# An embedding tower's tail: layer 2's bias on VectorE, GpSimd's rests dropped in two tiles, and a new order of steps

## The chip, the core and the metric

The kernel runs on one core of a Trainium2 chip. Its engines are TensorE (PE; its weight loads are shown as PEld), VectorE (DVE), ScalarE (ACT), GpSimd (POOL) and SyncE (SP). The metric is the device time in microseconds of one execution.

## What is computed

A recommendation tower over a batch of 512. For each example, 26 rows of 128 floats are looked up in 26 tables, joined with the dense row into 27 features, and all 351 products of pairs are taken; three dense layers follow.

```python
e = stack([tbl_k[ids[:, k]] for k in range(26)], axis=1)      # 512 x 26 x 128
c = concatenate([dense[:, None, :], e], axis=1)               # 512 x 27 x 128
g = einsum('bfd,bgd->bfg', c, c)[:, iu, ju]                   # 351 pairs, upper triangle
h = concatenate([dense, g, dense], axis=1)                    # 512 x 607
h = maximum(h @ W_top1 + b_top1, 0)                           # 512 x 512
h = maximum(h @ W_top2 + b_top2, 0)                           # 512 x 256
y = h @ W_top3                                                # 512 x 1
```

## The kernel before

The batch is cut into four tiles of 128 examples. Every engine has its own instruction stream; all of them walk the same list, STEPS, written out by plan_steps, and each does its own part of a step. Order on an engine is therefore the order of this list, and semaphores do the rest.

**Rows.** Eleven small tables are read by one-hot products: SP loads the whole table, ScalarE and VectorE split it into a high and a low part ("cast", "low") and mark the one-hot matrix ("mark"), and PE multiplies ("onehot", L669). PE also broadcasts the ids to all partitions ("bcast", L652) into two regions of the Gram banks, one for VectorE and, for the first two tables, one for ScalarE. The other fifteen tables are gathered by GpSimd with indirect DMAs (L380), tile by tile in four groups of 4, 4, 4 and 3 tables. After each group GpSimd clears a small tile, rest, and waits for it (L385). Tiles 0 to 2 are gathered into gath; tile 3 goes into the space of table. PE turns each gathered group with transposes ("group", L679) into a PSUM bank, and ScalarE or VectorE copies it into xT (L526, L530, L613). take(n) puts the next n groups into the list; GROUP_BEHIND says after which one-hot tables a group is turned early. These early groups use the last two Gram banks, all others a ring of four banks.

**Gram stage.** Per tile, PE computes the pair products in four units ("gram", L694, 32 records each, one PSUM bank each). ScalarE copies a unit into stage (L493), VectorE overlays two masked copies (L571, L574), and both move the result into pairs ("moves", L502 and L584).

**Dense layers.** "head" is layer 1's product with the dense row (L709), "layer1" the product with the pairs (L720), evicted with bias and relu by ScalarE (L512) and VectorE (L594) into h1T. "layer2" is a product of one row of ones with the bias row b2_row (L730) and four blocks of products (L735); VectorE then takes relu, the product with w3 and the sum over the 256 columns in one instruction (L603). "turn" transposes y, and SP stores it.

plan_banks gives each step its bank and the step that must have been evicted first. The list after the one-hot tables is this:

```python
    steps += gram(0, 0) + take(1) + gram(0, 1) + take(1) + gram(0, 2) + gram(0, 3) + [("sum",)]
    steps += moves(0) + grams(1)
    steps += moves(1) + layer1(0) + take(4) + [("layer2", 0)] + grams(2)
    steps += take(2) + moves(2) + layer1(1) + take(1) + [("layer2", 1)] + layer1(2) + take(1)
    steps += [("group_rest", *steps[-1][1:])] + grams(3) + moves(3)
    return steps + [("layer2", 2)] + last_layer1(3) + [("layer2", 3), ("turn",)]
```

Of the kernel before, what the change touches and what calls it, by code (L numbers as in the profile page):

```python
# [31 lines left out]
P = 128  # L32
# [28 lines left out]
GROUP_BEHIND = {1: 1, 3: 1, 5: 1, 7: 1, 8: 1, 9: 1}  # L61
# [8 lines left out]
REST = 256  # L70
LATE_TILE = TILES - 1
PARTS_OF_H1 = [[(0, 1), (2, 3)]] * (TILES - 1) + [[(0, 1), (2,), (3,)]]
# [41 lines left out]
def plan_steps():  # L114
# [28 lines left out]
    def gram(t, u):  # L143
        return [("gram", t, u)]

# [9 lines left out]
    def last_layer1(t):  # L155
        parts = range(len(PARTS_OF_H1[t]))
        return [("head", t, part) for part in parts] + [("layer1", t, part) for part in parts]
# [40 lines left out]

def plan_banks():

    bank_of, ring = {}, 0
    for s in USES:
# [6 lines left out]
    for s in USES:  # L209
# [14 lines left out]
def build(nc, dense_t, dense_qj_t, masks, ids_cols, ids_rows, tables, w_pairs, w_dense_a, w_dense_b, b1, w2, b2, w3, out):  # L224
    ctx = ExitStack()
    with ctx:
# [31 lines left out]
        b2_row = sb("b2_row", [1, H2])  # L258
        ones = sb("ones", [1, P])
        w3_bc = sb("w3_bc", [P, H2])  # L260
        h1T = sb("h1T", [P, 2, H1 // P, P])
        h2w = sb("h2w", [P, H2])
# [10 lines left out]
        bcast_full = sem("bcast_full")  # L273
# [30 lines left out]
        ones_ready = sem("ones_ready")  # L304
        y_turned = sem("y_turned")
# [10 lines left out]
        def bank_at(s):  # L316

            where, n = BANK_OF[s]
            if where == "ring":
                return bank[n // 2][:, n % 2, :]  # L320
            return gram[EARLY_REGION][:, n, :]

        @block.sync
        def _(sp):
# [30 lines left out]
            sp.dma_start(b2_row[:], b2).then_inc(b2_loaded, 16)  # L355
# [6 lines left out]
        def _(pool):  # L362
# [11 lines left out]
            for t in range(TILES):  # L374
# [3 lines left out]
                for g, group in enumerate(GROUPS):  # L378
# [6 lines left out]
                    nc.gpsimd.memset(rest[:], 0.0).then_inc(rested, 1)  # L385
                    pool.wait_ge(rested, len(GROUPS) * t + g + 1)
# [65 lines left out]
        def _(act):  # L452
# [4 lines left out]
            for s in STEPS:  # L457
# [9 lines left out]
                elif s[0] == "mark":  # L467
                    _, i, half = s
                    if half == 0:
                        if i < SCALAR_SPREADS:  # L470
                            act.wait_ge(bcast_full, i + 1)
# [62 lines left out]
        def _(dve):  # L534
# [7 lines left out]
            for s in STEPS:  # L542
# [9 lines left out]
                elif s[0] == "mark":  # L552
                    _, i, half = s
                    if half == 0:
                        dve.wait_ge(bcast_full, i + 1)
# [242 lines left out]
```

## Time and profile before

| | before |
|---|---|
| time, median of 3 runs | 139.5 us (139.14 to 139.61) |
| time of the profiled execution | 139.87 us |
| its span | 138.1 us |
| PE busy | 110.5 us (80%) |
| PE weight loads busy | 90.0 us (65%) |
| DVE busy | 75.5 us (55%) |
| ACT busy | 71.0 us (51%) |
| POOL busy | 68.4 us (50%) |

Busy times are those of one profiled execution, in its span. The time of an execution is a little longer than its span. Each engine's share is an average over stages that differ much, so the page's forty slices, the timeline and the chain of waits say more than the shares.

### The profile page before, as it was taken

Reading aid. Unit: us, or ns where it says so; the run is one execution under the profiler, and the core shown is the slowest. Engines: PE = TensorE matmul, PEld = TensorE weight load, DVE = VectorE, ACT = ScalarE, POOL = GpSimd, SP = SyncE. Lnnn points to the kernel's source line nnn. Section 1 sums busy time; section 2 is a strip of 40 time slices with the busy share of each in tenths; the row PEclk is TensorE's granted clock in tenths of the full one; section 3 lists DMA queues with packets and bytes.
Section 4 is the critical chain, followed back from the end, with each engine's and each line's share of the span. In section 5 each row is a group of like instructions: output and inputs, shape, how many; then the busy total and the mean of one; then the engine's idle time right before and its main releaser. Section 6 shows DMA issues by size and latency. Waiting matters only on the chain.

```text
span 138.1 us, 2414 instructions
## 1 busy us (share of the span) xinstructions
PE 110.5 (80%) x948; PEld 90.0 (65%) x948; DVE 75.5 (55%) x125; ACT 71.0 (51%) x138; POOL 68.4 (50%) x84
## 2 busy tenths in 40 slices
PE   5999999999999999854242221279999999989992
PEld 4786787768777778543131101179996998978980
DVE  2699999999999995100100000038873485126611
ACT  4597999999999999100020000037472273123520
POOL 4788878787878878877877878300000000000000
PEclk9999999999999999995555555555999999999999
DMA  3998474677867796221211212100000000000000
GB/s 83 320 325 298 154 195 159 240 231 192 213 253 246 211 385 253 61 57 38 57 45 50 57 38 57 38 7 0 5 0 0 5 5 0 0 0 5 0 0 1
DMA packets 6282, 14.78 MB, mean 107 GB/s; under 512 B 1840, under 2 KB 1973, under 8 KB 6272
## 3 DMA queue, kind: packets, MB, share of 16 engines
q1 hardware_dynamic: 4330, 10.68, 23.7%
q0 software_dynamic: 1920, 3.94, 10.4%
q8 instruction: 7, 0.11, 0.3%
q10 hardware_dynamic: 22, 0.02, 0.1%
q14 instruction: 3, 0.02, 0.1%
HBM read 14.64 MB, written 0.00 MB: 106 GB/s over the span
## 4 chain that ended last, share of the span: by engine, by line
PE 65%; issue 14%; ACT 9%; another core or an unknown queue 8%; DVE 2%; POOL 0%; POOLq 0%; ACTq 0%; DVEq 0%
PE bank L669 23%; PE gram L694 14%; PE bank L720 8%; PE bank L735 6%; PE gram L652 4%; PE bank L709 3%; PE bank L679 2%; ACT xT L523 2%; ACT xT L526 2%; PE bank L730 2%; ACT distance L479 2%; ACT onehot L483 2%; PE bank L657 2%; PE gram L679 1%
## 5 line engine op out<-in xcount | busy, mean ns | idle before, releaser
L380 POOL DMA_INDIRECT gath<-in_tbl,idx x45 | 48.1, 1068 | 14.3 <-issue 11.7
L669 PE MATMUL bank<-onehot,parts 128*128 128x512 f32 x176 | 44.7, 408 | 0.0
L694 PE MATMUL gram<-xT 128*64 128x54 f32 x512 | 24.6, 247 | 21.9 <-issue 20.7
L558 DVE TENSOR_TENSOR onehot<-gram,row 128x1536 fp32r<-128x1536 f32 x22 | 37.8, 1750 | 1.7 <-PE gram L652 1.7
L669 PEld LDWEIGHTS bank<-onehot,parts 128*128 128x128 f32 x176 | 33.5, 195 | 7.8 <-issue 0.7
L694 PEld LDWEIGHTS gram<-xT 128*64 128x64 f32 x512 | 22.2, 160 | 25.1 <-issue 23.2
L571 DVE COPY_PREDICATED stage<-overlaid,gram 128x192 f32<-128x192 int32 x16 | 5.9, 372 | 37.9 <-ACT stage L493 29.4
L493 ACT COPY stage<-gram 128x192 f32<-128x192 f32 x16 | 5.0, 320 | 39.7 <-remote 29.2
L380 POOL DMA_INDIRECT table<-in_tbl,idx x15 | 14.2, 948 | 4.4 <-issue 4.2
L483 ACT ACTIVATE onehot<-distance 128x512 fp32r<-128x512 f32 x22 | 13.9, 632 | 0.7
L550 DVE TENSOR_TENSOR parts<-table,parts 128x1024 fp32r<-128x1024 f32 (+1 forms) x12 | 13.5, 1127 | 0.0
L466 ACT CAST parts<-table 128x1024 fp32r<-128x1024 f32 (+1 forms) x12 | 11.6, 969 | 3.3 <-DMA table<-in_tbl 2.2
L479 ACT ACTIVATE distance<-ids_bc,minus_row 128x512 f32<-128x512 int32 x18 | 12.9, 714 | 0.0
L720 PE MATMUL bank<-pairs,wp 128*128 128x128 f32 x96 | 12.0, 276 | 0.0
L720 PEld LDWEIGHTS bank<-pairs,wp 128*128 128x128 f32 x96 | 11.3, 192 | 0.1
L502 ACT COPY pairs<-stage 32x96 f32<-32x96 f32 x32 | 8.6, 268 | 2.4 <-DVE stage L574 2.1
L584 DVE COPY pairs<-stage 32x96 f32<-32x96 f32 x32 | 7.7, 242 | 0.5
L735 PE MATMUL bank<-w_sb,h1T 128*128 128x256 f32 x32 | 8.0, 392 | 0.0
L523 ACT COPY xT<-bank 128x1024 f32<-128x1024 f32 (+1 forms) x6 | 6.1, 1020 | 2.2 <-issue 2.2
L735 PEld LDWEIGHTS bank<-w_sb,h1T 128*128 128x128 f32 x32 | 5.8, 189 | 1.9 <-issue 0.7
L512 ACT ACTIVATE h1T<-bank,b_sb 128x128 f32<-128x128 f32 x9 | 2.9, 365 | 7.2 <-PE bank L720 7.1
L526 ACT COPY xT<-bank 128x512 f32<-128x512 f32 (+2 forms) x6 | 3.7, 621 | 5.5 <-PE bank L679 2.9
(45 smaller groups left out, 77.3 us busy)
## 6 DMA issues: line engine op xcount, KB each, us to landing
table<-in_tbl SPq DMA_DIRECT2D x11, 512.0 KB, 3.8
ids_bc<-in_ids_rows SPq DMA_DIRECT2D x9, 256.0 KB
wp<-in_w_pairs SPq DMA_DIRECT2D x1, 768.0 KB
gath<-in_tbl,idx POOLq DMA_INDIRECT x45
w_sb<-in_w SPq DMA_DIRECT2D x1, 512.0 KB
dense_qj<-in_dense_qj SPq DMA_DIRECT2D x1, 256.0 KB
denseT<-in_dense_t SPq DMA_DIRECT2D x1, 256.0 KB
wd<-in_w_dense_a SPq DMA_DIRECT2D x1, 256.0 KB
```

Source lines behind the costliest of these rows:

```text
L380: nc.gpsimd.indirect_dma_start(gathered(t, s), None, tables[GATHERED[s]], bass.IndirectOffsetOnAxis(idx[:, t * TABLES + GATHERED[s]:t * TA ...
L466: nc.scalar.copy(parts[:, i % 2, 0, c], table[:, i % 3, c]).then_inc(high_ready, 1)
L479: nc.scalar.activation(distance[:, n % 2, :], scalar_ids(i), ACT.Abs, bias=minus_row[:, c:c + 1]).then_inc(distance_ready, 1)
L483: nc.scalar.activation(onehot[:, i % 2, c, :], distance[:, n % 2, :], ACT.Relu, bias=1.0, scale=-1.0).then_inc(onehots_ready["scalar"], 1)
L502: last = nc.scalar.copy(dst, src)
L523: nc.scalar.copy(dst, src).then_inc(freed["scalar"], 1)
L550: nc.vector.tensor_tensor(parts[:, i % 2, 1, c], table[:, i % 3, c], parts[:, i % 2, 0, c].bitcast(F32), ALU.subtract).then_inc(parts_read ...
L558: nc.vector.tensor_tensor(onehot[:, i % 2, c, :], bcast_bank(i, "vector").unsqueeze(1).broadcast_to([P, len(chunks), BATCH]), row[:, c].un ...
L669: last = nc.tensor.matmul(dst, parts[:, i % 2, part, c * DIM:(c + 1) * DIM], onehot[:, i % 2, c, :], start=(c == 0 and part == 0), stop=(c ...
L694: last = nc.tensor.matmul(gram[u // 2][64 * half:64 * half + 64, u % 2, q * 2 * FEATURES:(q + 1) * 2 * FEATURES], items, items[:, :, 0:FEA ...
L720: last = nc.tensor.matmul(dst[:, n * P:(n + 1) * P], wp[:, r, c * P:(c + 1) * P], pairs[:, t % 2, r, :], start=False, stop=(r == BLOCKS - ...
L735: last = nc.tensor.matmul(dst[:, 0:H2], h1T[:, t % 2, c, :], w2_sb[:, c, :], start=False, stop=(c == H1 // P - 1))
```

## The change

- Tile 1's last two groups are turned right after the last one-hot table, ahead of the Gram stage.
- In the list behind, tile 2's groups are taken two and two around layer 1 of tile 0, with tile 1's moves behind them, and tile 3's groups one by one.
- GpSimd's rests stay in tiles 0 and 1 only.
- Layer 2's bias for tiles 0, 1 and 2 is added by VectorE from b2_bc, the bias broadcast to all partitions, into a new tile h2, ahead of its relu. Tile 3 keeps the product with ones; it is now a step of its own, "bias", ahead of tile 3's last group.
- Tile 3's last two groups and its layer 1 use Gram banks; their waits are on staged.
- The broadcast of ids signals ScalarE and VectorE by a semaphore each.

```diff
-GROUP_BEHIND = {1: 1, 3: 1, 5: 1, 7: 1, 8: 1, 9: 1}
+GROUP_BEHIND = {1: 1, 3: 1, 5: 1, 7: 1, 8: 1, 9: 1, NOH - 1: 2}
...
+RESTING_TILES = 2
+BIAS_BY_TENSOR = (LATE_TILE,)
...
-    steps += gram(0, 0) + take(1) + gram(0, 1) + take(1) + gram(0, 2) + gram(0, 3) + [("sum",)]
-    steps += moves(0) + grams(1)
-    steps += moves(1) + layer1(0) + take(4) + [("layer2", 0)] + grams(2)
-    steps += take(2) + moves(2) + layer1(1) + take(1) + [("layer2", 1)] + layer1(2) + take(1)
-    steps += [("group_rest", *steps[-1][1:])] + grams(3) + moves(3)
-    return steps + [("layer2", 2)] + last_layer1(3) + [("layer2", 3), ("turn",)]
+    def heads(t):
+        return [("head", t, part) for part in range(len(PARTS_OF_H1[t]))]
+
+    def products(t):
+        return [("layer1", t, part) for part in range(len(PARTS_OF_H1[t]))]
+
+    steps += grams(0) + [("sum",)] + moves(0) + grams(1) + take(2) + layer1(0) + take(2) + moves(1)
+    steps += [("layer2", 0)] + grams(2) + moves(2) + layer1(1) + take(1) + [("layer2", 1)] + take(1) + layer1(2)
+    steps += take(1) + [("bias", 3)] + take(1)
+    steps += [("group_rest", *steps[-1][1:])] + grams(3) + moves(3) + [("layer2", 2)] + heads(3)
+    return steps + products(3) + [("layer2", 3), ("turn",)]
...
+def late_group(s):
+    return s[0] == "group" and s[1] == LATE_TILE and s[2] >= len(GROUPS) - 2
+
+def late_layer1(s):
+    return s[0] == "layer1" and s[1] == LATE_TILE
...
-        if early_group(s):
-            bank_of[s] = ("early", (s[1] * len(GROUPS) + s[2]) % 2)
+        if early_group(s) or late_group(s):
+            bank_of[s] = ("unit", 2 * EARLY_REGION + (s[1] * len(GROUPS) + s[2]) % 2)
+        elif late_layer1(s):
+            bank_of[s] = ("unit", s[2])
...
-            sp.dma_start(b2_row[:], b2).then_inc(b2_loaded, 16)
+            sp.dma_start(b2_bc[:], b2.broadcast_to([P, H2])).then_inc(b2_loaded, 16)
...
-                    nc.gpsimd.memset(rest[:], 0.0).then_inc(rested, 1)
-                    pool.wait_ge(rested, len(GROUPS) * t + g + 1)
+                    if t < RESTING_TILES:
+                        nc.gpsimd.memset(rest[:], 0.0).then_inc(rested, 1)
+                        pool.wait_ge(rested, len(GROUPS) * t + g + 1)
...
-                    nc.vector.scalar_tensor_tensor(out=h2w[:], in0=bank_at(s)[:, 0:H2], scalar=0.0, in1=w3_bc[:],
+                    before_relu = bank_at(s)[:, 0:H2]
+                    if t not in BIAS_BY_TENSOR:
+                        if t == 0:
+                            dve.wait_ge(b2_loaded, 16)
+                        before_relu = h2[:]
+                        nc.vector.tensor_tensor(h2[:], bank_at(s)[:, 0:H2], b2_bc[:], ALU.add).then_inc(biased, 1)
+                        dve.wait_ge(biased, t + 1)
+                    nc.vector.scalar_tensor_tensor(out=h2w[:], in0=before_relu, scalar=0.0, in1=w3_bc[:],
                                                    op0=ALU.max, op1=ALU.mult, accum_out=y[:, t:t + 1]
                                                    ).then_inc(freed["vector"], 1)
...
-                        last = nc.tensor.matmul(bcast_bank(i, engine), pick[:, i:i + 1].broadcast_to([NOH, P]),
-                                                ids_r[:], start=True, stop=True)
-                    last.then_inc(bcast_full, 1)
+                        nc.tensor.matmul(bcast_bank(i, engine), pick[:, i:i + 1].broadcast_to([NOH, P]),
+                                         ids_r[:], start=True, stop=True).then_inc(bcast_full[engine], 1)
...
-
+                    if late_group(s):
+
+                        pe.wait_ge(staged, len(UNITS) * t)
...
+                elif s[0] == "bias":
+                    pe.wait_ge(b2_loaded, 16)
+                    pe.wait_ge(ones_ready, 1)
+                    for engine in evicted_by(FREED_WITH[("layer2", s[1])]):
+                        wait_evicted(engine, FREED_WITH[("layer2", s[1])])
+                    nc.tensor.matmul(bank_at(("layer2", s[1]))[:, 0:H2], ones[:], b2_bc[0:1, :], start=True, stop=False)
...
-                    for engine in evicted_by(FREED_WITH[("layer1", t, part)]):
-                        wait_evicted(engine, FREED_WITH[("layer1", t, part)])
+                    if t == LATE_TILE:
+
+                        pe.wait_ge(staged, len(UNITS) * t + part + 1)
+                    else:
+                        for engine in evicted_by(FREED_WITH[("layer1", t, part)]):
+                            wait_evicted(engine, FREED_WITH[("layer1", t, part)])
...
-                        pe.wait_ge(b2_loaded, 16)
-                        pe.wait_ge(ones_ready, 1)
-                    nc.tensor.matmul(dst[:, 0:H2], ones[:], b2_row[:], start=True, stop=False)
...
-                                                    start=False, stop=(c == H1 // P - 1))
+                                                    start=(c == 0 and t not in BIAS_BY_TENSOR),
+                                                    stop=(c == H1 // P - 1))
```

## Rows read from the trace of the kernel before

**Rows 1.** The page's forty equal slices of the span: PE, granted clock, GB/s.
```profile
PE   5999999999999999854242221279999999989992
...
PEclk9999999999999999995555555555999999999999
...
GB/s 83 320 325 298 154 195 159 240 231 192 213 253 246 211 385 253 61 57 38 57 45 50 57 38 57 38 7 0 5 0 0 5 5 0 0 0 5 0 0 1
```

**Rows 2.** Windows: stretch, its length, busy time of each engine, clock, DMA share.
```profile
60.00:90.00 30.00, 8.49 (x53) 6.14 (x50) 0.58 (x2) 1.03 (x2) 21.86 (x27) 0.53 0.18 48
90.00:96.00 6.00, 5.38 (x101) 5.48 (x103) 3.57 (x13) 3.18 (x11) 0.00 (x0) 0.50 0.02 4
```

**Rows 3.** Timeline, 57 to 98 us: start, length, engine, line, idle before.
```profile
58.00 1.14 PE L694 MATMUL gram<-xT 128*64 128x54 f32 x32 [0.68 <-ACT xT L523]
...
59.67 0.50 PE L694 MATMUL gram<-xT 128*64 128x54 f32 x9
...
66.52 0.32 ACT L493 COPY stage<-gram 128x192 f32<-128x192 f32 x1 [8.57 <-remote]
...
90.62 7.64 PE L694 MATMUL gram<-xT 128*64 128x54 f32 x170 [1.06 <-issue]
...
90.69 0.32 ACT L493 COPY stage<-gram 128x192 f32<-128x192 f32 x1 [20.61 <-remote]
```

**Rows 4.** Timeline of GpSimd, 62 to 88 us.
```profile
62.63 0.95 POOL L380 DMA_INDIRECT gath<-in_tbl,idx  x1 [0.31 <-issue]
63.58 0.33 POOL L385 MEMSET rest<- 128x256 f32 x1
64.18 0.95 POOL L380 DMA_INDIRECT gath<-in_tbl,idx  x1 [0.27 <-issue]
65.43 0.95 POOL L380 DMA_INDIRECT gath<-in_tbl,idx  x1 [0.30 <-issue]
...
86.65 0.95 POOL L380 DMA_INDIRECT table<-in_tbl,idx  x1 [0.30 <-issue]
```

**Rows 5.** DMA view of 88 to 92 us: GB/s in forty slices of 0.1 us.
```profile
GB/s 0 0 0 328 164 82 82 0 0 0 0 0 0 0 0 0 0 0 0 0 0 0 0 0 0 0 0 0 0 0 0 0 0 0 0 164 0 0 0 0
```

**Rows 6.** DMA view, PE's instruction queue: 56.0 to 56.5 us, then 91.5 to 92.0.
```profile
q8 instruction: 1, 0.02, 11.5%
...
q8 instruction: 1, 0.02, 12.0%
```

**Rows 7.** Chain of waits in order of time: start, length, what.
```profile
98.26 0.64 PE bank L709 x4
...
103.93 0.69 PE bank L730 x2
...
115.45 0.62 PE bank L730 x2
...
121.94 0.38 ACT xT L526
...
126.31 0.62 PE bank L730 x2
...
129.75 2.88 PE bank L720 x24
132.63 0.62 PE bank L730 x2
133.25 1.94 PE bank L735 x8
```

**Rows 8.** Chain of waits, the head.
```profile
5.28 2.33 PE bank L657 x10
```

**Rows 9.** Timeline of PE: tile 2's transposes.
```profile
101.87 1.80 PE L679 MATMUL bank<-ident,gath 128*128 128x128 f32 x15
```

**Rows 10.** Timeline of ScalarE: tile 3's moves.
```profile
127.41 2.22 ACT L502 COPY pairs<-stage 32x96 f32<-32x96 f32 x8 [0.73 <-DVE stage L574]
```

**Rows 11.** Timeline of VectorE: the sum of wd, and layer 2's relu.
```profile
94.03 0.68 DVE L618 TENSOR_TENSOR wd<-wd 128x512 f32<-128x512 f32 x1
...
135.21 0.42 DVE L603 SCALAR_TENSOR_TENSOR h2w<-bank,w_bc 128x256 f32<-128x256 f32 x1 [2.87 <-PE bank L735]
```

More of the change, by code:

```diff
@@ L141, in plan_steps @@
         steps += take(GROUP_BEHIND.get(i, 0))
-    def gram(t, u):
-        return [("gram", t, u)]
     def grams(t):
@@ L153, in layer1 @@
         return [step for part in range(len(PARTS_OF_H1[t])) for step in (("head", t, part), ("layer1", t, part))]
-    def last_layer1(t):
-        parts = range(len(PARTS_OF_H1[t]))
-        return [("head", t, part) for part in parts] + [("layer1", t, part) for part in parts]
-    steps += gram(0, 0) + take(1) + gram(0, 1) + take(1) + gram(0, 2) + gram(0, 3) + [("sum",)]
-    steps += moves(0) + grams(1)
-    steps += moves(1) + layer1(0) + take(4) + [("layer2", 0)] + grams(2)
-    steps += take(2) + moves(2) + layer1(1) + take(1) + [("layer2", 1)] + layer1(2) + take(1)
-    steps += [("group_rest", *steps[-1][1:])] + grams(3) + moves(3)
-    return steps + [("layer2", 2)] + last_layer1(3) + [("layer2", 3), ("turn",)]
+    def heads(t):
[7 more added lines that the diff above has]
+    return steps + products(3) + [("layer2", 3), ("turn",)]
 STEPS = plan_steps()
@@ L196, in early_group, with first_touches @@
     return s[0] == "group" and s[1] * len(GROUPS) + s[2] < EARLY_GROUPS
+def late_group(s):
+    return s[0] == "group" and s[1] == LATE_TILE and s[2] >= len(GROUPS) - 2
+def late_layer1(s):
+    return s[0] == "layer1" and s[1] == LATE_TILE
+def first_touches():
+    touched = [("layer1" if s[0] == "head" else "layer2", *s[1:]) if s[0] in ("head", "bias") else s for s in STEPS]
+    return list(dict.fromkeys(s for s in touched if s in USE))
 def plan_banks():
     bank_of, ring = {}, 0
-    for s in USES:
-        if early_group(s):
-            bank_of[s] = ("early", (s[1] * len(GROUPS) + s[2]) % 2)
+    for s in first_touches():
+        if early_group(s) or late_group(s):
+            bank_of[s] = ("unit", 2 * EARLY_REGION + (s[1] * len(GROUPS) + s[2]) % 2)
+        elif late_layer1(s):
+            bank_of[s] = ("unit", s[2])
         else:
@@ L208, in plan_banks @@
     emptied_by, holder = {}, {}
-    for s in USES:
+    for s in first_touches():
+        if late_group(s) or late_layer1(s):
+            continue
         if bank_of[s] in holder:
@@ L257, in build @@
         w2_sb = sb("w2_sb", [P, H1 // P, H2])
-        b2_row = sb("b2_row", [1, H2])
+        b2_bc = sb("b2_bc", [P, H2])
         ones = sb("ones", [1, P])
@@ L261, in build @@
         h1T = sb("h1T", [P, 2, H1 // P, P])
+        h2 = sb("h2", [P, H2])
         h2w = sb("h2w", [P, H2])
@@ L272, in build @@
         pick_ready = sem("pick_ready")
-        bcast_full = sem("bcast_full")
+        bcast_full = {"scalar": sem("bcast_full_for_scalar"), "vector": sem("bcast_full_for_vector")}
         ids_bc_loaded = [sem(f"ids_bc_loaded{i}") for i in range(NOH)]
@@ L304, in build @@
         ones_ready = sem("ones_ready")
+        biased = sem("biased")
         y_turned = sem("y_turned")
@@ L320, in bank_at @@
                 return bank[n // 2][:, n % 2, :]
-            return gram[EARLY_REGION][:, n, :]
+            return gram[n // 2][:, n % 2, :]
         @block.sync
@@ L470, in _ @@
                         if i < SCALAR_SPREADS:
-                            act.wait_ge(bcast_full, i + 1)
+                            act.wait_ge(bcast_full["scalar"], i + 1)
                         else:
@@ L554, in _ @@
                     if half == 0:
-                        dve.wait_ge(bcast_full, i + 1)
+                        dve.wait_ge(bcast_full["vector"], i + 1)
                     chunks = half_chunks(half)[0]
@@ L642, in _ @@
                     dst = bank_at(s)
-                    if s in FREED_WITH and s[0] != "layer1":
+                    if s in FREED_WITH and s[0] != "layer1" and s != ("layer2", LATE_TILE):
                         for engine in evicted_by(FREED_WITH[s]):
@@ L685, in _ @@
                     first_quad, quads = UNITS[u]
-                    if n == 0:
+                    if t == 0 and u // 2 == EARLY_REGION:
                         wait_evicted("scalar", [s for s in EVICTIONS["scalar"] if early_group(s)][-1])
```

## The prediction

> **What bounds the kernel now.** I read the page's forty slices first. PE is saturated until slice 16, nearly idle until about 90 us, and saturated again to the end; the granted clock is at its half level (1.2 GHz) for most of the idle part [rows 1]. So there are three stages: one-hot products up to 57.9 us, a starved stage, and a tail. The window view prices the middle one: in 30 us PE ran 53 matmul records, 8.49 us of work [rows 2]. The Gram products it was running are cheap: right after, 101 records took 5.38 us at half clock [rows 2], 53 ns each.
>
> The timeline says how it starts and ends [rows 3]. From 58.00 us the first Gram unit runs 32 records in 1.14 us at full speed and nine more go through at 59.67; then they drip. ScalarE copies unit 0 only at 66.52 us, although PE had finished it by 59.14, and the next unit only at 90.69. PE resumes at 90.62. Both engines come back within 0.1 us of each other, so this is no wait inside the Gram code. What had just ended is GpSimd: its last gather was issued at 86.65 and took 0.95 us [rows 4], and the last gather bytes moved at about 88.7 us [rows 5]. I take this as the likeliest release: the starved stage ends about 3.0 us after the last gather instruction ends. It is inferred from coincidence; the trace names no releaser.
>
> From 90.62 us the chain of waits is TensorE nearly without a hole to 135.19 us (133.25 + 1.94) [rows 7]. That tail is the second bound.
>
> **What the change does to the starved stage.** It removes the GpSimd memset "rest", and the wait behind it, after each group of gathers in tiles 2 and 3: eight rests. A gather that follows a gather starts 1.25 us after it; one that follows a rest starts 64.18 - 62.63 = 1.55 us after the previous [rows 4]. Each rest costs 0.30 us. Seven of the eight lie before the last gather: 7 x 0.30 = 2.1 us earlier. If the release hangs on GpSimd's last instruction instead, the eighth memset (0.33 us, as at 63.58) goes too: 2.4 us. If it hangs on neither: 0. I take 2.1.
>
> The Trainium skill, "DMA: Bandwidth & Descriptors", section on the anatomy of one DMA on the SWDGE path, puts about 2.0 us of fixed cost on such a DMA, most of it the receipt of the written bytes ahead of the semaphore. The 1.9 us from the last bytes (88.7) to the release (90.62) agree with it; by that rule the release is the last gather's completion and the term is 2.1, by GpSimd's last instruction it would be 2.4.
>
> Turning tile 1's last two groups (4 + 3 transposes) ahead of the Gram stage adds 7 transposes beside ScalarE's eviction of the last pair, where PE waited 0.7 us anyway (57.3 to 58.0), so they cost at most 7 x 0.12 - 0.68 = 0.16 us there [rows 3, 9]. The banks they take are Gram unit banks 2 and 3, which tile 1's first two groups leave before that. In exchange three of them no longer drip in the starved stage, and PE gets at most 7 Gram records further in it; the 2.1 us that the stage loses take back about 3 to 4 (53 records in 30 us). Net 4 x 53 ns, 0.2 us. ScalarE has the two evictions ahead of its first Gram copy; it was idle then.
>
> **The head.** Splitting bcast_full lets VectorE start its first mark one broadcast product (about 0.5 us) earlier. The chain there is PE's own ten filler transposes, 5.28 us for 2.33 us, and the first one-hot product follows them at once [rows 8]: worth nothing; if VectorE were the hidden pacer of the whole one-hot stage it would be worth up to 0.5 us. I take 0. The bias load grows from 1 KB to the size of the w3 row's broadcast, 128 KB, on SP's queue behind w2; the only things behind it are w3 and the output's store, and its first user runs after 105 us. Cost 0; if its cover were gone, about 0.35 us, from 128 KB at the 385 GB/s of slice 14 [rows 1].
>
> **The tail, term by term.**
> - Tile 0's bias product goes from PE: 0.69 us on the chain at 103.93 [rows 7]. Tile 1's: 0.62 us at 115.45 [rows 7]. Both lie on PE's unbroken run, so both come out whole.
> - Before, 15 transposes of tile 2 stood in one block, over at 101.87 + 1.80 = 103.67 [rows 9], and PE then waited for VectorE's copies until 103.93 [rows 7]: 0.26 us. Now 8 transposes come before layer 1 of tile 0 and 7 after it. The number is the same; the wait goes, since bank 1 of the ring, which layer 2 now uses, was emptied by ScalarE some 2 us before. What replaces it as latest is VectorE's h1T of part 1 (0.61 us after the product), and the 7 transposes (7 x 0.12 = 0.84 us) cover it with 0.2 us to spare.
> - Tile 1's moves go behind those evictions. Counted from the end of tile 1's Gram: 8 transposes 1.0, layer 1 of tile 0 3.6 (98.26 to 101.87 [rows 7, 9]), 7 transposes 0.8, one eviction 0.6, so the moves run from about 6.0 to 8.2, at 2.22 us [rows 10]. Their user, layer 1 of tile 1, is reached after another 1.9 of layer 2 and 3.9 of Gram, at about 11.2. They do delay the copy of Gram unit (2,0), by about 0.3 us; VectorE needs less time for a unit than PE, so this is regained. Cost 0; if not, 0.3.
> - Tile 2's bias product goes too (0.62 us at 126.31) but does not come out whole: products of tile 3 wait for tile 3's moves. PE's part of them begins at 129.75 on the chain, and ScalarE's moves ended at 127.41 + 2.22 = 129.63 [rows 7, 10]. Now PE arrives 0.62 us earlier and waits: gain, with 0.05 us from the moves' end to the start, about 0.06 us. The moves are the new limit.
> - Tile 3's bias product leaves the end (0.62 us at 132.63) and is paid ahead of tile 3's Gram (0.62 us): 0. It doesn't fill the 0.38 us wait for ScalarE's xT copy [rows 7], since it is queued ahead of the last transposes and not behind them. At the end, layer 2 then starts at once; its last block of two products is needed 6/8 x 1.94 = 1.45 us later, and ScalarE's last h1T was ready before the second of them even with the bias product's 0.62 us in front.
> - The new VectorE adds: nearest rows 0.42 us (same 128 x 256, one PSUM input) and 0.68 us (128 x 512) [rows 11]; I take 0.45 with its semaphore. Tiles 0, 1 and 2 only, and VectorE waits there in each; the last tile has none. Cost 0. Uncovered they would cost 3 x 0.45 = 1.35.
>
> Sum of the tail: 0.69 + 0.62 + 0.26 + 0.06 = 1.63 us; bounds 0.0 (1.63 - 1.35 - 0.3, adds and late copy uncovered) and 2.2 (if tile 2's bias too came out whole).
>
> **The sum.** 2.1 + 0.2 + 1.6 = 3.9 us. The profiled execution has a span of 138.1 us and a time of 139.87; the median is 139.5, 0.37 lower. So: span 134.2, own time 136.0, median 135.6 us. A difference under 0.3% (0.4 us) is about what a measurement can't tell.
>
> **Rivals.**
> - *The release has nothing to do with the gathers* (a fixed time). For: no releaser is named. Against: two engines released together just after the gathers. Then only the tail counts: 139.5 - 1.6 = 137.9.
> - *It is tied to PE's instruction stream.* PE's instruction queue fetched at 56.0 to 56.5 and again only at 91.5 to 92.0 [rows 6], so the starved stage lies in one block. Seven transposes more ahead of the Gram products take their place in the quick part of the block, and seven records less drip, at 30 / 53 = 0.57 us each: 4.0 us. 139.5 - 4.0 - 1.6 = 133.9. Against it: ScalarE starves too. The Trainium skill, "Runtime: NRT & Kernel Launch", section on instruction fetch, says that blocks of 256 instructions are fetched while the current one runs and that crossing is mostly hidden; by that rule this rival drops out, and the rows, one packet of 0.02 MB each, agree with the block size (256 times 64 bytes) and say nothing of the rate in between.
> - *The starved stage shrinks or goes*, because ScalarE and VectorE aren't caught behind a late group eviction. Bound: tile 3's rows. The last gather ends at 85.5, lands and signals by 88.5; from ScalarE's last xT copy (121.94) to the end the old kernel takes 16.2 us [rows 7], and the transposes ahead of it 0.4: a span of 105, median 106.5. Anything between that and 135 is possible. For: ScalarE now has nothing of tile 1 to turn in that stage. Against: Gram copies, which remain, were the latest of all.
> - *Slower: without rests the starvation starts sooner.* The first rests removed stand late in the one-hot stage and just ahead of the drip. If it begins already in the last one-hot table, ahead of 58.00, then at the release, still 2.1 us earlier, all of tile 0's Gram is undone: 128 records and not 42. 86 x 53 ns = 4.6 us, and the pair and group evictions, about 1 us, come behind it too: 135.6 + 5.6 = 141.2. It decides once more than 3.9 + 0.4 us of work is pushed behind the release, that is from about 80 records on. Against it: in the one-hot stage four gathers in a row never held PE up.
>
> **How the numbers follow.** Forecast 0.45, fixed release 0.14, instruction stream 0.06, shrunk stage 0.12: together faster, 0.77. Earlier starvation 0.23, of which 0.05 lands within 0.3% and 0.18 slower. Predicted 135.6; the likeliest case's own range is 134.7 (2.4 + 0.2 + 2.2) to 137.2 (2.1 + 0.2 + 0.0). The range over all, 131.0 to 141.3, leaves out most of the shrunk stage and the far end of the slow case, some 0.15.
>
> **What would show it.** GpSimd's last gather near 84.6; PE back at full rate near 88.5, ScalarE with it; from the end of tile 1's Gram to the last layer 2 product 35.3 us in place of 36.93; two records at the bias line; PE waiting about 0.5 us for the moves ahead of tile 3's products. Wrong it is if PE's return doesn't follow the last gather by 3 us, or if the drip starts anywhere but at the second Gram unit.

## The result, and the profile after

The changed kernel takes 138.6 us in the median of 26 runs, the kernel before 139.5 us in as many. Ratios, here and in the table below, are taken from the fast executions alone, which leaves out nine of the changed kernel's (four at 139.2 to 139.8 us, five at 148 to 150). The ratio is 0.989, with a 95% interval of 0.9865 to 0.9915. The forecast was 135.6 us. So the direction held and the size did not: 1.5 us by the ratio, 0.9 by the medians, in place of 3.9. The profiled execution has a span of 137.2 us, 0.9 us less than that of the kernel before, and a time of 138.98.

The page of the changed kernel: PE, granted clock and GpSimd in forty slices, against [rows 1].

```profile
PE   5999999999999999932121100159999999989892
...
POOL 2878788778788878777777777100000000000000
PEclk9999999999999999995555555555999999999999
```

The three stages are still there. GpSimd's work ends one slice before PE's empty stretch does. The windows ask how empty that is, against [rows 2].

```profile
60.00:90.00 30.00, 4.70 (x21) 3.68 (x22) 0.00 (x0) 0.00 (x0) 19.84 (x22) 0.52 0.18 48
90.00:96.00 6.00, 5.10 (x99) 4.97 (x100) 1.94 (x7) 1.27 (x4) 0.00 (x0) 0.54 0.01 4
```

PE ran 21 records there in place of 53, and ScalarE and VectorE none at all. Next the timeline, against [rows 3, 4]; first PE, then ScalarE, then GpSimd's last gather.

```profile
57.71 1.43 PE L723 MATMUL gram<-xT 128*64 128x54 f32 x32
59.62 0.21 PE L723 MATMUL gram<-xT 128*64 128x54 f32 x1 [0.48 <-issue]
61.01 0.27 PE L723 MATMUL gram<-xT 128*64 128x54 f32 x2 [1.19 <-issue]
...
78.68 0.25 PE L723 MATMUL gram<-xT 128*64 128x54 f32 x1 [2.55 <-issue]
81.48 0.25 PE L723 MATMUL gram<-xT 128*64 128x54 f32 x1 [2.55 <-issue]
...
91.36 0.32 ACT L514 COPY stage<-gram 128x192 f32<-128x192 f32 x1 [31.89 <-remote]
...
85.29 0.94 POOL L400 DMA_INDIRECT table<-in_tbl,idx  x1 [0.30 <-issue]
```

The last gather starts at 85.29 us and not at 86.65, as the rests' removal should make it, but PE is released later, not earlier: at 91.28 us and not at 90.62 (next fence). The lag from the last gather's start to the release grew from 4.0 to 6.0 us, and 201 of the 256 Gram records of tiles 0 and 1 are left then, in place of 170.

The chain of waits from the release to the end, against [rows 7]: start, length, what.

```profile
91.28 7.95 PE gram L723 x201
99.22 1.02 PE bank L708 x8
...
104.58 1.73 PE bank L771 x8
106.31 3.87 PE gram L723 x128
...
120.72 0.62 PE bank L733 x2
...
129.56 0.04 issue
129.60 2.94 PE gram L759 x24
132.54 1.74 PE bank L771 x8
134.29 0.02 issue
134.31 0.42 DVE h2w L631
```

One bias product is left (L733). The tail, from the end of tile 1's Gram at 99.22 to the last layer 2 product at 134.28, takes 35.06 us; before it took 36.93 (98.26 to 135.19 [rows 7]), and the forecast was 35.3. So the tail gave 1.9 us, and the starved stage took 1.0 of it back, as tile 1's Gram ends 0.96 us later.

### The profile page after: what moved, and what is told of

Same layout as the page of the kernel before. It is cut to its first block, busy times and chain, and to the rows that moved or that the text cites. A ratio compares the mean times of both kernels' runs of the same rounds, so it can differ in the third digit from the quotient of the medians.

```text
span 137.2 us, 2398 instructions
## 1 busy us (share of the span) xinstructions
PE 105.2 (77%) x942; PEld 86.9 (63%) x942; DVE 76.6 (56%) x128; ACT 70.8 (52%) x138; POOL 66.1 (48%) x76
## 4 chain that ended last, share of the span: by engine, by line
PE 75%; issue 20%; ACT 2%; DVE 1%; POOL 0%; POOLq 0%; DVEq 0%; ACTq 0%
PE bank L696 31%; PE gram L723 16%; PE bank L759 6%; PE gram L680 4%; PE bank L771 4%; PE gram L708 4%; PE gram L759 2%; PE bank L748 2%; PE bank L708 2%; PE bank L684 2%; ACT pairs L523 1%; PE bank L667 1%; PE bank L733 0%; DVE h2w L631 0%; PE bank L777 0%
## 5 line engine op out<-in xcount | busy, mean ns | idle before, releaser
L723 PE MATMUL gram<-xT 128*64 128x54 f32 x512 | 22.5, 238 | 27.3 <-issue 26.9
L723 PEld LDWEIGHTS gram<-xT 128*64 128x64 f32 x512 | 20.6, 153 | 29.7 <-issue 29.0
L759 PE MATMUL bank<-pairs,wp 128*128 128x128 f32 x72 | 9.0, 275 | 0.0
L759 PEld LDWEIGHTS bank<-pairs,wp 128*128 128x128 f32 x72 | 8.5, 192 | 0.0
L547 ACT COPY xT<-gram 128x512 f32<-128x512 f32 (+2 forms) x11 | 6.5, 612 | 3.4 <-PE gram L708 3.4
L680 PE MATMUL gram<-ids_r,pick 11*128 11x512 f32 x13 | 6.5, 547 | 0.0
```

The lines of the kernel that those rows point to most:

```text
L680: nc.tensor.matmul(bcast_bank(i, engine), pick[:, i:i + 1].broadcast_to([NOH, P]), ids_r[:], start=True, stop=True).then_inc(bcast_full[en ...
L723: last = nc.tensor.matmul(gram[u // 2][64 * half:64 * half + 64, u % 2, q * 2 * FEATURES:(q + 1) * 2 * FEATURES], items, items[:, :, 0:FEA ...
L759: last = nc.tensor.matmul(dst[:, n * P:(n + 1) * P], wp[:, r, c * P:(c + 1) * P], pairs[:, t % 2, r, :], start=False, stop=(r == BLOCKS - ...
```

## Experiments

**The runs at a glance.** Ratios are to the kernel before, from runs on the same chip. "Last gather" is the start of its instruction, "release" the start of PE's first long run after it, "left" the Gram records of tiles 0 and 1 from there on, all in the profiled execution.

| run | median us | ratio, 95% interval | last gather | release | left |
|---|---|---|---|---|---|
| before | 139.46 | | 86.65 | 90.62 | 170 |
| changed | 138.61 | 0.989 (0.9865 to 0.9915) | 85.29 | 91.28 | 201 |
| e1, no gathers of tile 3 | 115.9 | 0.8339 (0.827 to 0.8409) | 65.31 | 68.36 | 197 |
| e2, all rests kept | 136.48 | 0.9815 (0.9771 to 0.9858) | 86.73 | 90.44 | 162 |
| e3, bias on PE | 138.2 | 0.9955 (0.9927 to 0.9982) | 84.13 | 89.42 | 180 |
| e4, before without late rests | 139.05 | 1.0007 (0.9985 to 1.0029) | 84.54 | 89.78 | 184 |
| e5, Gram after the gathers | 136.72 | 0.9844 (0.9774 to 0.9915) | 84.14 | 89.45 | 214 |
| e6, forty large products | 138.4 | 0.9957 (0.9924 to 0.999) | 84.04 | 89.47 | 221 |
| e7, 256 after each gather | 122.6 | 0.8858 (0.8786 to 0.8931) | 91.99 | | |
| e8, eight rests of 1024 | 126.97 | 0.9151 (0.9104 to 0.9198) | 90.61 | | |
| e9, before with e7's rests | 122.64 | none | 92.52 | | |
| e10, 8 after each gather | 136.67 | 0.9837 (0.9776 to 0.9898) | 86.86 | 90.29 | 156 |
| e11, 256 without the wait | 134.25 | 0.9598 (0.9501 to 0.9695) | 89.17 | | |
| e12, 512 after each gather | 121.65 | 0.875 (0.8702 to 0.8799) | 99.50 | | |
| e13, changed kernel again | 137.9 | 0.9882 (0.9837 to 0.9928) | 84.18 | 89.94 | 209 |
| e14, rests in tiles 0 to 2 | 137.96 | 0.9899 (0.9857 to 0.9942) | 85.24 | 90.12 | 186 |
| e15, rests in tiles 0, 1, 3 | 138.51 | 0.989 (0.9853 to 0.9927) | 85.37 | 90.28 | 205 |
| e16, 384 after each gather | 119.05 | 0.8371 (0.8298 to 0.8444) | 95.37 | | |
| e17, Gram after tile 3's first group | 139.3 | 0.9993 (0.9946 to 1.004) | 84.68 | 90.37 | 206 |
| e18, ninety large products | 150.73 | 1.0811 (1.0627 to 1.0996) | 84.48 | 87.84 | 256 |

### Is the stage the gathers' (e1)?

```diff
-            for t in range(TILES):
...
+            for t in range(TILES - 1):
...
-                    pe.wait_ge(rows_in[t][g], 16 * len(GROUPS[g]))
+                    pe.wait_ge(rows_in[min(t, LATE_TILE - 1)][g], 16 * len(GROUPS[g]))
```

> The changed kernel without tile 3's fifteen gathers: tile 3 reuses tile 2's gathered rows, so its result is not the reference's for that tile, and GpSimd ends near 67 us in place of 86. If GpSimd's gathers hold TensorE down, the starved stage ends 3 to 5 us after the last one, near 71 us, and the time falls by about 20 us to 118. If it ends at a fixed time, TensorE returns near 91 us as before and the time stays within 1 us of 138.

Measured: 115.9 us, ratio 0.834. The last gather starts 20.0 us earlier than in the changed kernel and PE is released 22.9 us earlier. Timeline of e1, the end of the drip:

```profile
67.66 0.25 PE L721 MATMUL gram<-xT 128*64 128x54 f32 x1 [0.26 <-issue]
68.36 7.13 PE L721 MATMUL gram<-xT 128*64 128x54 f32 x197 [0.46 <-issue]
```

A release at a fixed time is refuted: the stage is caused by the gathers. But the lag is 3.05 us here and 6.0 in the changed kernel, so it isn't "last gather plus a constant" either.

### The parts of the change (e2, e3, e4, e13 to e15)

```diff
-RESTING_TILES = 2
+RESTING_TILES = TILES
```

> The changed kernel with GpSimd's rests back in all four tiles. My forecast had 2.1 to 2.4 us for the rests, so this would be 2.1 to 2.4 us slower than the changed kernel (near 141). If the release does not follow the gathers, it is the same within 0.5 us.

Measured: 136.5 us. With all rests the new order is 1.9% faster than before; without them it is 1.1% faster. The ratio of the two is 0.9815 / 0.989 = 0.992, and the intervals barely miss each other (0.9858 and 0.9865; that of e13, the same kernel again, overlaps). So the rests in tiles 2 and 3 are worth some 0.8% to this kernel, or nothing; that they cost it 2.1 us is refuted.

```diff
-BIAS_BY_TENSOR = (LATE_TILE,)
+BIAS_BY_TENSOR = tuple(range(TILES))
...
-    steps += [("layer2", 0)] + grams(2) + moves(2) + layer1(1) + take(1) + [("layer2", 1)] + take(1) + layer1(2)
+    steps += [("bias", 0), ("layer2", 0)] + grams(2) + moves(2) + layer1(1) + take(1) + [("bias", 1), ("layer2", 1)] + take(1) + layer1(2)
...
-    steps += [("group_rest", *steps[-1][1:])] + grams(3) + moves(3) + [("layer2", 2)] + heads(3)
+    steps += [("group_rest", *steps[-1][1:])] + grams(3) + moves(3) + [("bias", 2), ("layer2", 2)] + heads(3)
```

> The changed kernel with all four bias products back on TensorE, each just ahead of its tile's layer 2. By the tail's sum it is 0.62 + 0.62 + 0.06 to 0.62 us slower than the changed kernel, 1.3 to 1.9. If the removed products were hidden anyway, 0 to 0.5.

Measured: ratio 0.9955, against 0.989 with the bias on VectorE: 0.65% or 0.9 us, under the 1.3 to 1.9 expected. (The interval, from 0.9927, lies just clear of the changed kernel's; e13's, the same kernel again, reaches 0.9928.) In the two profiles the time from the end of tile 1's Gram to the end of the span is 39.4 us (96.80 to 136.2) and 38.0 (99.22 to 137.2), 1.4 us apart, where the three products had been priced at 0.69 + 0.62 + 0.06 = 1.37.

```diff
-                    nc.gpsimd.memset(rest[:], 0.0).then_inc(rested, 1)
-                    pool.wait_ge(rested, len(GROUPS) * t + g + 1)
+                    if t < 2:
+                        nc.gpsimd.memset(rest[:], 0.0).then_inc(rested, 1)
+                        pool.wait_ge(rested, len(GROUPS) * t + g + 1)
```

> The kernel before with the rests of tiles 2 and 3 left out and nothing else changed. Release by the last gather: 2.1 to 2.4 us faster than before, 137.2. Release at a fixed time: same as before within 0.5 us. Starvation that starts sooner without rests: slower than before by 1 us or more.

Measured: ratio 1.0007 (0.9985 to 1.0029). This is the rests' term by itself, in the old kernel. The last gather did start 2.1 us earlier (86.65 to 84.54), and the time did not change. The lag went from 4.0 to 5.2 us and 14 more records were left.

The next three repeat the changed kernel and put the rests back into one tile at a time.

> The changed kernel once more, for a second profile and for times beside the next two. If the late release is its property, TensorE returns 5 us or more after the start of the last gather again. If it belonged to one execution, it returns 4 us after it or less, as in the kernel before.

```diff
-                    if t < RESTING_TILES:
+                    if t < RESTING_TILES + 1:
```

> The changed kernel with the rests of tile 2 back (four), tile 3 without. If the backlog is what the last gathers leave behind, it is built up again over tile 3's fifteen: release 5 us after the last gather, time between the changed kernel (0.989 of before) and the one with all rests (0.982).

```diff
-                    if t < RESTING_TILES:
+                    if t != 2:
...
-                        pool.wait_ge(rested, len(GROUPS) * t + g + 1)
+                        pool.wait_ge(rested, len(GROUPS) * (t if t < 2 else 2) + g + 1)
```

> The changed kernel with the rests of tile 3 back, tile 2 without. If the backlog is what the last gathers leave behind, this has the short release, 4 us after the last gather, and the time of the kernel with all rests, about 0.982 of before. If the backlog is laid in tile 2, it stays at 5 us.

Measured: 0.9882, 0.9899 and 0.989. The changed kernel repeats, and four rests, in either tile, change nothing that shows in the time; the short release and the better time expected of e15 did not come. In the profiles the lag is 4.9 us with four rests (e14, e15), between e2's 3.7 and the changed kernel's 5.8 to 6.0. The second profile of the changed kernel starts otherwise, though. Timeline of PE in e13:

```profile
61.77 1.93 PE L723 MATMUL gram<-xT 128*64 128x54 f32 x28 [4.19 <-issue]
```

Here PE waited 4.19 us for instructions ahead of its very first Gram unit (1.61 us in e15), where the first profile shows no wait there. So where the starvation begins differs between executions, of one kernel too.

### What drips, and why (e5, e6, e17, e18)

```diff
+                    if n == 0:
+                        pe.wait_ge(rows_in[LATE_TILE][len(GROUPS) - 1], 16 * len(GROUPS[-1]))
                     wait_slots(t, u)
```

> The changed kernel with one wait more: TensorE starts the Gram stage only when tile 3's last gather has signalled. If the late release (6.0 us after the start of the last gather) is a backlog behind the gathers themselves, TensorE starts about 6 us after that gather here too, near 91 us. If the backlog is made by TensorE's own dripping instructions, the signal comes 3 to 4 us after the start of the last gather and the Gram stage starts near 88.5. All 256 records of tiles 0 and 1 then run after it, 55 more than behind the changed kernel's release, 3 us.

Measured: 136.7 us, no slower than the changed kernel though PE does nothing for 28.7 us. So what PE does in the starved stage is worth next to nothing, and PE's own instructions don't cause it. Timelines of PE and ScalarE in e5 (the view ends at 93 us; the second run goes on to 214 records):

```profile
86.68 2.60 PE L725 MATMUL gram<-xT 128*64 128x54 f32 x42 [28.73 <-DMA table<-in_tbl,idx]
89.45 3.76 PE L725 MATMUL gram<-xT 128*64 128x54 f32 x76 [0.18 <-issue]
...
89.64 0.32 ACT L514 COPY stage<-gram 128x192 f32<-128x192 f32 x1 [30.81 <-PE gram L725]
```

The last gather's completion reaches PE at 86.68 us, 2.5 us after its instruction started. ScalarE still copies its first unit only at 89.64. So the effect of the gathers outlasts their last signal by 2.8 us or so.

```diff
-    steps += grams(0) + [("sum",)] + moves(0) + grams(1) + take(2) + layer1(0) + take(2) + moves(1)
+    steps += [("ballast",)] + grams(0) + [("sum",)] + moves(0) + grams(1) + take(2) + layer1(0) + take(2) + moves(1)
...
+                if s[0] == "ballast":
+                    for _ in range(40):
+                        nc.tensor.matmul(bank[1][:, 1, :], parts[:, 0, 0, 0:DIM], onehot[:, 0, 0, :], start=True, stop=True)
```

> The changed kernel with forty 128 x 512 products of the one-hot stage's kind (results unused) between the turned groups and the first Gram unit. If the gathers starve any TensorE instruction, they drip too: far over 9 us for the forty, and the time grows. If only instructions that come faster than a share drip, the forty run at 0.22 us each (9 us) beside the gathers, the Gram stage starts near 67 us and drips from there, and the time grows by little, 1 to 2 us.

Measured: 9.4 us of additional products for next to no time (ratio 0.9957). Timeline of PE in e6:

```profile
57.03 9.36 PE L684 MATMUL bank<-onehot,parts 128*128 128x512 f32 x40
66.31 1.02 PE L726 MATMUL gram<-xT 128*64 128x54 f32 x20
69.11 0.21 PE L726 MATMUL gram<-xT 128*64 128x54 f32 x1 [1.78 <-issue]
```

The forty ran at full speed in the middle of the gathers. I first read this as "large products don't drip". But a count in other runs suggests something else: some 30 to 40 Gram records go through before the drip. It is 41 in the kernel before (32 + 9 [rows 3]), 42 in e3 and e4, 39 in e2 and 38 in e1, but only 32 in the changed kernel and 28 to 30 in e13 to e15; after e5's long wait it is 42. Forty large products fit into such a stock, that is, instructions that had reached PE before the gathers held them up. The last two runs tell the readings apart.

```diff
+                    if n == 0:
+                        pe.wait_ge(rows_in[LATE_TILE][0], 16 * len(GROUPS[0]))
                     wait_slots(t, u)
```

> PE waits, ahead of its first Gram product, for the first group of tile 3 (its signal comes at about 73 us, with eleven gathers still to be issued). Theory S, supply: while gathers run, PE's instructions reach it slowly, and what it did at speed at the start of the starved stage (32 to 42 records in every run so far) was a stock of instructions that had arrived before. Then the idle wait fills the stock, some 35 to 45 Gram records run in one burst right after the wait, in the middle of the gathers, and the drip of one or two per 0.70 us begins behind them and lasts to about 89.5 us. Theory R, rate: each small Gram product itself is held up while gathers run. Then no burst follows the wait: one to four records per 0.70 us from the first on. Both expect the release at 89.3 to 91.5 us, 210 to 215 records left, and a median of 137 to 139 us.

Timeline of PE in e17; GpSimd gathers every 1.25 us until 85.6 us.

```profile
73.61 2.48 PE L725 MATMUL gram<-xT 128*64 128x54 f32 x41 [15.79 <-DMA table<-in_tbl,idx]
76.94 0.25 PE L725 MATMUL gram<-xT 128*64 128x54 f32 x1 [0.85 <-issue]
78.38 0.25 PE L725 MATMUL gram<-xT 128*64 128x54 f32 x1 [1.19 <-issue]
80.49 0.25 PE L725 MATMUL gram<-xT 128*64 128x54 f32 x1 [1.86 <-issue]
```

The last experiment is e6 with ninety products in place of forty.

> Ninety products of 128 x 512 on data that is there already run ahead of the Gram stage; their results are not used. Forty of them had run at full speed in 9.36 us, with twenty Gram records behind them before the drip. Theory S, supply: the forty came out of the stock of about 40 records, and the next twenty were what arrived in those 9 us. Then the ninety do not run through: the first 60 or so end near 71 us, the others drip at one or two per 0.70 us, no Gram record but a few runs before the release at 89.5 us, and about 250 are left then: 139 to 142 us. Theory R, rate: large products do not drip beside gathers. Then all ninety run in 21 us, to about 78 us, and the Gram records drip only behind them: some 235 left at the release, 138 to 140 us.

Timeline of PE in e18:

```profile
62.20 4.60 PE L684 MATMUL bank<-onehot,parts 128*128 128x512 f32 x19
67.35 0.85 PE L684 MATMUL bank<-onehot,parts 128*128 128x512 f32 x3 [0.55 <-issue]
69.47 0.39 PE L684 MATMUL bank<-onehot,parts 128*128 128x512 f32 x1 [1.28 <-issue]
...
85.75 0.58 PE L684 MATMUL bank<-onehot,parts 128*128 128x512 f32 x1 [2.20 <-issue]
87.84 16.51 PE L684 MATMUL bank<-onehot,parts 128*128 128x512 f32 x57 [1.51 <-issue]
```

Both are decided for the supply. In e17 small products run 41 in a row at 60 ns each with nine gathers still to start, and then one per 0.7 to 2.8 us. (Its median, 139.3 us, is a little above the 137 to 139 expected, and 0.7 above the changed kernel's; why isn't known.) In e18 large products drip like small ones: eleven in the 18.4 us from 69.47 to 87.84. It missed in its size, 150.7 us against 139 to 142, because its drip began after 22 and not after 60, so 57 were left behind the release. In that profile PE had already waited 1.58 and 1.50 us for instructions just before (at 56.04 and 61.90 us), so its stock was probably not full.

So in the starved stage PE isn't short of data or of speed: its instructions reach it slowly, from four or five products per 1.4 us at the start of the stage in the kernel before to one in 2.8 us in the changed one. What it runs at speed is a stock; after a long wait (e5, e17) that is 41 or 42 products with their 42 weight loads, and fewer where it came straight from other work. The Trainium skill, "TensorE: Matmul & The Clock Gate", under "Engine queue depths", gives 64 entries to PE's queue; the 83 records of e17's burst are more than that, and the rows decide.

### Pacing the gathers (e7 to e12, e16)

If the gathers shut the others out, a rest is not lost time but the others' share.

```diff
                         ).then_inc(rows_in[t][g], 16)
+                        if t >= RESTING_TILES:
+                            rests += 1
+                            nc.gpsimd.memset(rest[:], 0.0).then_inc(rested, 1)
+                            pool.wait_ge(rested, len(GROUPS) * RESTING_TILES + rests)
```

> The changed kernel with a rest after every gather of tiles 2 and 3, thirty in place of eight. If rests are what gives TensorE its share, the last gather starts about 22 x 0.30 = 6.6 us later than with eight (93 us), TensorE gets more Gram records before it, and the release comes 3 us or less after it: near 96, with most of the 256 records done; time 136 to 140. If rests are only lost time, 6 us slower than with eight.

Measured: 122.6 us, ratio 0.886, far below the 136 to 140 expected. A gather now starts every 1.55 us in place of 1.25, and the last one 7 us later. The page of e7:

```profile
PE   4999999999999999999966658999689999899891
...
POOL 3787878778788779888888888888888000000000
PEclk9999999999999999999999986999965799999999
```

PE's hole is gone, and with it most of the half clock (mean granted clock 0.957 in place of 0.876). Its timeline in the stretch that had dripped:

```profile
62.37 1.27 PE L728 MATMUL gram<-xT 128*64 128x54 f32 x22 [0.35 <-issue]
63.95 0.57 PE L728 MATMUL gram<-xT 128*64 128x54 f32 x12 [0.31 <-issue]
```

```diff
-RESTING_TILES = 2
+LONG = 1024
+RESTING_TILES = TILES
...
+                        nc.gpsimd.memset(rest[:, 0:REST if t < 2 else LONG], 0.0).then_inc(rested, 1)
```

> The changed kernel with the eight rests of tiles 2 and 3 back and each about 0.7 us longer (1024 columns in place of 256). If the path that holds TensorE drains in a rest, the last gather starts 5 us later than with short rests, but more than the 94 records of the run with short rests are done before the release: time within 1 us of 136.5 or better. If rests are only lost time, 5 us slower.

Measured: 127.0 us. The same kind of rest, eight long ones, does less than thirty short ones but most of it.

> The kernel before with a rest after every gather of tiles 2 and 3 (thirty in place of eight), its order and its bias products unchanged. If the rests alone open the starved stage, this too falls to about 124, and what is left between it and the changed kernel with the same rests (122.6) is the tail: 1.5 to 2 us. If the changed kernel's order is what lets TensorE use the share, this stays above 130.

Measured: e7's lines in the kernel before give 122.64 us in 4 runs (119.5 to 124.03, too scattered for a ratio): the same as e7. With paced gathers the rest of the change shows no gain.

```diff
+                            nc.gpsimd.memset(rest[:, 0:8], 0.0).then_inc(rested, 1)
```

> The changed kernel with a rest after every gather of tiles 2 and 3, but of 8 columns in place of 256. If it is the time between gathers that counts, a gather then follows about 1.35 to 1.45 us after the one before (1.55 with 256 columns), the backlog drains less, and the time lies between 122.6 and 136.5, near 130. If any memset with its wait empties the path, it is 1 to 3 us faster than 122.6, as GpSimd is done sooner.

Measured: 136.7 us, where 130 was expected. The wait and a memset of 0.12 us, a gather every 1.35 us, leave the drip; it is not the number of rests that helps, nor the wait by itself.

```diff
+                            if rests > 8:
+                                pool.wait_ge(rested, len(GROUPS) * RESTING_TILES + rests - 8)
+                            nc.gpsimd.memset(apart[:, rests % 8 * REST:rests % 8 * REST + REST], 0.0).then_inc(rested, 1)
```

> The changed kernel with a 256-column memset after every gather of tiles 2 and 3 into one of eight places in turn, so that GpSimd never waits for the memset it has just issued. If spacing by the memset's own 0.33 us does it, the time is within 1 us of 122.6. If the wait for completion is what empties the path, the starved stage is back: 134 or more.

Measured: 134.3 us with e7's memset but no wait for it, a gather every 1.45 us. PE then gets mostly four to six products per 0.72 us.

```diff
+LONG = 512
...
-        rest = sb("rest", [P, REST])
+        rest = sb("rest", [P, LONG])
```

> As the run with a rest after every gather, with 512 columns in place of 256 (0.27 us more each, thirty times, 8 us on GpSimd's last gather). If TensorE has all it can use with 256 columns, GpSimd becomes the bound and the time grows by 5 to 8 us, to 128 to 130. If TensorE still drips with 256, part of it comes back and the growth is under 4 us.

The lines of e7 stand in this run too. Measured: 121.65 us, no faster than e7 beyond 1%. The drip is gone entirely, but the chain now runs through GpSimd (chain of waits of e12):

```profile
97.74 0.95 POOL table L402
98.69 0.55 POOL rest L409
99.50 2.56 DMA table<-in_tbl,idx
102.19 0.89 PE gram L714 x3
103.52 5.35 PE gram L729 x128
```

> A rest of 384 columns after each gather of tiles 2 and 3, a gather every 1.65 us or so: last gather near 95.7 (92.0 with 256 columns, 99.5 with 512). If the starved stage is gone by then and GpSimd is the bound, 3.8 us faster than with 512 columns, near 118. If TensorE still drips at this pace, no better than 121.

With LONG = 384: 119.05 us, ratio 0.837, the fastest of all and 15% faster than the changed kernel (0.8371 / 0.989 = 0.846; by the medians, 119.05 to 138.61, 14%). Its timeline of PE:

```profile
66.97 1.24 PE L729 MATMUL gram<-xT 128*64 128x54 f32 x28 [0.40 <-issue]
68.62 1.25 PE L729 MATMUL gram<-xT 128*64 128x54 f32 x27 [0.42 <-issue]
70.28 1.23 PE L729 MATMUL gram<-xT 128*64 128x54 f32 x27 [0.41 <-issue]
```

One burst per gather period of 1.65 us, one pause of 0.4. (In this profiled execution the one-hot stage had ended late, at 62.5 us in place of 57; the four executions took 115.84 to 120.61 us.) By spacing the medians are: 1.25 us 138.6, 1.35 us 136.7, 1.45 us 134.3, 1.55 us 122.6, 1.65 us 119.05, 1.76 us 121.65. The step is between 1.45 and 1.55, where the two runs also differ in the wait (e11 has none); past 1.65 GpSimd is the bound.

## Why the prediction was wrong

- **The release, 2.1 us: the step that failed.** It had two halves. "Seven rests of 0.30 us" was right as far as GpSimd goes: without them the last gather starts at 84.0 to 85.3 us in place of 86.65 (in the changed kernel's first profile, at 85.29, its gathers also began 0.4 us late). "The starved stage ends about 3.0 us after the last gather instruction ends" was a constant read from one execution, and it isn't one: from the last gather's start it is 3.05 us in e1, 3.7 to 4.0 with eight rests in tiles 2 and 3, 4.9 with four, 5.2 to 6.0 with none (3.4 in e18, perhaps because its large products, 0.29 us each, need fewer instructions per us). Nor is the release the last gather's completion, as the prediction also argued: in e5 its signal reached PE 2.5 us after the gather's start, and the full rate came 2.8 us after that. e4 measured the term alone: 0.0 in place of 2.1, to within 0.4 us either way. In the new order it is rather negative (e2).
- **The transposes moved ahead, 0.2 us.** The forecast had PE do about four Gram records more than before in the stage. The profiles show fewer without rests: 47 to 76 of the 256 (55 and 47 in the changed kernel and e13, 72 in e4, 76 in e3), 86 before and 94 in e2. The changed kernel had 31 more records left than before. At 53 ns [rows 2] they would cost 1.6 us behind the release; in the profile they cost 0.3, since the run of 201 took 7.95 us where that of 170 took 7.64 [rows 3]. The granted clock came back sooner: from 94 to 96 us it was 0.63 here and 0.50 before. That is partly luck: in e13 the run of 209 took 8.62 us. With the release 0.66 us later that is the 0.96 us that the stage lost. What the seven transposes gave by themselves wasn't measured; e2, the new order with all rests, has 8 records more done than before.
- **The head, 0.** Nothing in the runs speaks against it; it wasn't tried alone.
- **The tail, 1.63 us: about right.** 1.9 measured in the profile. e3 bears out the bias term in the profile (1.4 against 1.37), and 0.9 of it in the medians. Before tile 3's products PE waits 0.56 us for the moves, where 0.5 was forecast. The three adds take 0.42 us each on VectorE (at 107.05, 116.31 and 129.40) and stay off the chain. Timeline of PE:

```profile
129.60 2.94 PE L759 MATMUL gram<-pairs,wp 128*128 128x128 f32 x24 [0.56 <-ACT pairs L523]
```

- **The rivals.** The fixed release fell with e1, though its number, 137.9, is nearest to the result: right sum, wrong mechanism. The shrunk stage didn't come; e7 shows that it exists, but it takes more rest and not less. "Slower without rests" had the sign of the truth: the rests did hold something open. Its mechanism, a starvation that starts sooner, was seen in e13 and e15 and not in the first profile. Its price, all 128 records of tile 0 undone at the release, never came in the changed kernel: 47 of the 256 were done in e13. What changed in every run was the lag and the rate of the drip. "It is tied to PE's instruction stream" was given 0.06, and supply is what e17 and e18 show. I dropped it for two reasons. ScalarE starved too, which shows only that PE isn't the only one hit. And the Trainium skill, "Runtime: NRT & Kernel Launch", section on instruction fetch, says that blocks of 256 instructions are fetched ahead. The trace agrees on the blocks: one packet of 0.02 MB at each end of the stage [rows 6]. Inside one block, though, instructions came slowly, as e17 and e18 show. Its price was wrong as well: seven records fewer in the drip don't end it sooner, since the gathers end it.

**What stays open.** What it is that gathers at 1.25 us take from the other engines, and why it ends 3 to 6 us after the last one's start: later with fewer rests before it. A backlog that drains would do that, but no row shows one. And whether ScalarE's late copies are slow supply too, or PE's signal that reaches it late; in e17 PE had finished the first unit by about 75.5 us and ScalarE copied it at 90.48. In e18 PE's part of three copies was over by 62.5 us, and ScalarE made them at 70.21, 75.85 and 81.56, one every 5.6 us; that looks like slow supply, but isn't shown. Two shares are also not separated: pacing by the time between gathers or by GpSimd's wait for its own memset, since e11 and e7 differ in both (e10 shows only that the wait with a short memset isn't enough).

## What to carry to other kernels

An engine that waits for "issue" with its data ready is short of instructions: count what runs before the drip, let the stock fill with a wait elsewhere, and look for the same burst. A lag read off one execution is a measurement of that execution; before a sum hangs on it, ask what else would move it. And where GpSimd gathers back to back, try slower gathers before faster ones: here 0.3 to 0.4 us of rest after each gather of two tiles was worth 11 to 16% against the kernel before, and taking the last rests away was worth nothing.

## What the hardware showed unexpectedly

- Gathers started every 1.25 us leave PE down to one product in 0.7 to 2.8 us, small or large; at every 1.55 us the stage is nearly whole (e7, e17, e18).
- Pauses in the drip are near multiples of 0.70 us (PE starts at 88.48, 89.88, 90.58 and 91.28 in the changed kernel).
- After a long wait PE runs 41 small products with 42 weight loads in 2.48 us with the supply nearly shut (e17); in e13 and e15, without such a wait, it was 28 and 29.
- The granted clock follows the hole: 0.876 in the changed kernel, 0.957 in e7, 0.986 in e16. Part of e7's and e16's gain is that the Gram products behind it run at the full level.
